# Edge sums of a graph network: from one running sum per step, all stored, to three tile accumulators at register offsets, each tile stored once

## The chip, the core and the metric

The kernel runs on one core of a Trainium2 chip. The core has five engines with an instruction queue each: TensorE (PE, matrix products into PSUM), VectorE (DVE), ScalarE (ACT), GpSimd (POOL) and SyncE (SP, which here only issues transfers), and 16 DMA engines that all queues share. The metric is device time in microseconds from the launch to the last store.

## The reference, cut to what matters

There are 6250 nodes with 256 features and 200000 edges, sorted by their target node. A graph layer, a linear attention and a mixture of eight experts are added to x:

```
xn  = layernorm(x)
weight = einsum('rb,bio->rio', w_comp, bases)            # 32 relations from 8 bases, 256 x 256
msg = (xn @ weight)[src, rel_type] * norm                # one message for each edge
gnn = relu(segment_sum(msg, dst))                        # the edge sums
x1  = x + gnn + linear_attention_block(xn)
out = x1 + experts(layernorm(x1))                        # 8 experts of three layers, soft weights
```

By linearity the kernel sums, for each node and each basis, the gathered xn rows of its edges with weight `w_comp[rel, basis] * norm`, and multiplies the sums with the bases afterwards.

## The kernel before, in words

**Tiles, groups, steps.** The nodes form 49 tiles of 128 (`TILES`), a tile 8 groups of 16 nodes (`TGROUPS`, `GN`). The edges stand in chunks of 128; a step is one chunk taken for one group, and there are 1968 steps: 123 iterations (`ITERS`) of 16 (`UN`). A group has one step or several in a row. The order of the tiles is found at the start, on the chip.

**One step.** POOL gathers the 128 rows of xn of the chunk into a ring slot (L834, `steps`), with 8 rows of lead. PE multiplies the ring slot with a selection matrix of 128 edges x (16 nodes x 8 bases) in two matmuls (`step_mm`, through the helper `mm` at L1873) into PSUM, 256 values a partition. The selection matrix of four steps is made by one DVE instruction (L1440, `selm`). DVE adds the step's PSUM to the sum of the step before (L1486):

```
dve.scalar_tensor_tensor(acc[:, k % ACCR, :], acc[:, (k - 1) % ACCR, :], keepc[:, k:k + 1],
                         PS[:, a:a + C], ALU.mult, ALU.add
                         ).then_inc(sem("acc_done"), 1)
```

`keepc` is 1 where a step has the group of the step before, else 0, so that the sum restarts; it is made for 16 steps at a time by a DVE comparison (L1449) of neighbours in `grow`, the group of each step. The DVE instruction runs in pairs of steps (`pair`), and PE's step s waits for the sum of step s - 2 (two pairs of PSUM slots). SP stores four steps' sums at a time, whether or not a group has ended (`keep_steps`, L590), into `step_sums` in DRAM, 512 KB.

**A tile's sums.** When all of a tile's steps are behind, SP loads the last step of each of its 8 groups (`load_agg`, L616 to L620): 8 row numbers into registers, then 8 transfers of 128 KB. ACT copies them into the order that the combine wants (`agg_order`, L1028 to L1032, two halves a tile), and PE multiplies them with the bases (the combine, L2076). The row numbers are computed once, by DVE in iteration 16 (`last_steps`, L1555 to L1571), stored to `last_steps` and loaded as one row (`last_row`).

**The stages.** The start (0 to 108 us) sorts out steps, edge fields and norms: group numbers `gint` go to DRAM (`gflat`, L549) and come back as `grow` in each partition; the types of the edges go out in four parts (`keep_types`, L554). Iterations 0 to 16 (the first stage) carry the projections of all tiles for the attention. Iterations 17 to 23 (`FORE` = 7, the middle iterations) carry the attention's rest for the first tiles. Then come eleven blocks of 9 iterations (`BLK`): each carries the experts of one block's four tiles, the combine and the attention of the next one's. A tail of experts without steps ends it. Within an iteration every engine has a list written by hand of what stands at which step; SP's has stores, types, tiles, queries, and expert weights in this order. The expert weights are loaded again for each block (`split_in`, `w_zero`, `w_one`).

**Other lines named later.** The gather's wait for a ring slot is an instruction of its own ahead of it on POOL (`wait_apart`). L1009 is an ACT result of the attention; L1053 and L619 hold register work of ACT and SP; L1220 loads and asserts a flag on DVE.

Of the kernel before, what the change touches and what calls it, by code (L numbers as in the profile page):

```python
# [4 lines left out]
F32 = mybir.dt.float32  # L5
# [8 lines left out]
P = 128  # L14
# [22 lines left out]
SUP = 4  # L37
# [22 lines left out]
ACCR = UN  # L60
# [20 lines left out]
FORE_BANKS = 3  # L81

# [64 lines left out]
def gps_layer(nc, x, src, dst, etype, eweight, bases, w_comp, Wq, Wk, Wv, Wm, W1, W2, g1, b1, g2, b2,  # L147
              Wr, br, fW1, fb1, fg1, fbe1, fm1, fv1, fW2, fb2, fg2, fbe2, fm2, fv2, Wo, bo, out):
    ctx = ExitStack()
    with ctx:  # L150
# [22 lines left out]
        stepD = nc.dram_tensor("step_sums", [ITERS * UN + 1, P, C], F32).ap()  # L173
        lastD = nc.dram_tensor("last_steps", [4 * P, 1], I32).ap()
# [10 lines left out]
        group_no = sb("group_no", [P, 4])  # L185
# [11 lines left out]
        last_row = sb("last_row", [1, 4 * P], I32)  # L197
# [18 lines left out]
        relhot_at = (RING + ACCR) * C + 5 * BATCH * P  # L216
        fo_in = [t[:, 4 * EW:5 * EW].rearrange("p (k n) -> p k n", k=KH) for t in (w_zero, w_one)]

        def carver(name, words):
# [3 lines left out]
            def carve(n, at=None):  # L223
# [7 lines left out]
        GROWS = SPAD + 2  # L231
        carve = carver("steps", RING * C + ACCR * C + 6 * BATCH * P + 5 * SPAD // 2 + GROWS + UN * GN + UN * BASES + UN +
                       SETS * UN)
        ring = carve(RING * C).rearrange("p (r n) -> p r n", r=RING)
        acc = carve(ACCR * C).rearrange("p (r n) -> p r n", r=ACCR)
        selm = carve(NB * BATCH * P).rearrange("p (u s n b) -> p u s n b", u=NB, s=BATCH, b=BASES)
        relb = carve(BATCH * P)
        carve(BATCH * P)
        t0 = (RING + ACCR) * C + 6 * BATCH * P
        table = carve(2 * SPAD).rearrange("p (f s) -> p f s", f=2)  # L240
        places = carve(SPAD // 2).bitcast(BF16)
        grow = carve(GROWS).bitcast(I32)
# [9 lines left out]
        lnst = carve((LT + 1) * 6, (RING + ACCR) * C).rearrange("p (t n) -> p t n", n=6)  # L252
        lnmv = carve(TILES * 2, (RING + ACCR) * C + 128).rearrange("p (t n) -> p t n", n=2)
        lnv, lnsq, lny, lnt, lnu, lnw_, lnb = (carve(TILES, (RING + ACCR) * C + 256 + 64 * n) for n in range(7))
# [7 lines left out]
        FEED = 15 * SUP * C  # L262
# [5 lines left out]
        at_words = ffn(8 * C)  # L268
        at_in = at_words.rearrange("p (h g n) -> p h g n", h=KH, g=8)
        at_nodes = at_words.rearrange("p (h n b) -> p h b n", h=KH, b=BASES)  # L270
        agg = ffn(8 * C).rearrange("p (h b n) -> p h b n", h=KH, b=BASES)
# [3 lines left out]
            over(n, [KH, SUP * P], "feed", (11 + i) * SUP * C)  # L275
# [20 lines left out]
        last_junk = m1_carve(SPAD // 2).bitcast(BF16)  # L296
# [29 lines left out]
        s_pick = carve_s(3 * TILES).rearrange("p (a n) -> p a n", a=3)  # L326
        assert so[0] <= 11400
        so[0] = 11400
        bnrow = carve_s(10 * P)[0:2 * EXPERTS, :].rearrange("p (v n) -> p v n", v=10)
        bnt = carve_s(4 * P)[0:2 * EXPERTS, :].rearrange("p (v n) -> p v n", v=4)  # L330
        bnd = carve_s(2 * P)[0:2 * EXPERTS, :].rearrange("p (l n) -> p l n", l=2)
# [57 lines left out]
        last_n, last_at, last_off, last_pad = (sb(n, [P, 4]) for n in ("last_n", "last_at", "last_off", "last_pad"))  # L389
        last_i = sb("last_i", [P, 4], I32)  # L390
# [25 lines left out]
        def wait_apart(eng, name, value):  # L416
# [14 lines left out]
                    "b_agg", "b_xt", "x_high", "f_h1", "f_h2", "r_exp"),  # L431
# [43 lines left out]
        def _(sp):  # L475
# [25 lines left out]
            sp.dma_start(stepD[ITERS * UN, :, :], zrow[:, 0:C]).then_inc(sem("setup_out"), 16)  # L501
# [42 lines left out]
            with nc.allow_non_contiguous_dma(reason="one word per chunk"):  # L544
                sp.wait_ge(sem("gint_ready"), 1)
                sp.dma_start(gflat.rearrange("(j p) a -> p (j a)", p=P), gint[:, :],
                             allow_slow_non_contiguous=True).then_inc(sem("grow_in"), 16)
            sp.wait_ge(sem("grow_in"), 16)
            sp.dma_start(grow[:, 1:SPAD + 1], gflat.rearrange("s a -> a s").to_broadcast([P, SPAD])  # L549
                         ).then_inc(sem("grow_in"), 16)  # L550
# [15 lines left out]
            for q in range(1, 4):  # L566
                keep_types(q)
            sp.wait_ge(sem("sel_ready"), LEAD)
# [12 lines left out]
            sp.wait_ge(sem("setup_out"), 16)  # L581

            tregs = [sp.alloc_register(f"tile{k}") for k in range(2 * SUP + 1)]
            lregs = [sp.alloc_register(f"last{k}") for k in range(8)]
# [63 lines left out]

            def m1_it(it):

                for k in range(UN):
                    if k % BATCH == BATCH - 1:
                        keep_steps(it, k)
                    if k == 13:
# [12 lines left out]
            def fore_its(tiles):  # L667

                for step in range(FORE * UN):
                    i, k = divmod(step, UN)  # L670
                    it = FORE_AT + i
                    if k % BATCH == BATCH - 1:
                        keep_steps(it, k)
# [1578 lines left out]
```

## Time and profile before

| | |
|---|---|
| median of 3 runs | 3306.75 us (3302.28 to 3309.79) |
| profiled execution | 3307.76 us, span 3306.0 us |
| mean granted clock of TensorE | 0.971 |
| busy share of the span | PE 88%, DVE 68%, POOL 60%, ACT 30% |
| moved by DMA | 852.69 MB, 258 GB/s |

The profiled execution is one run, recorded by the hardware profiler; its time is the span and 1.76 us around it. A busy share is a mean over stages that have different limits. Matmuls are pipelined, and an engine counts as busy only for its instructions, not for register work, waits or the issuing of transfers. Idle time is put down to what released the engine at its end.

### The profile page before, as it was taken

The numbers are of one execution on the slowest core, as the hardware profiler recorded it, in microseconds if no ns is written. First come the engines' busy times: TensorE is split into PE (matmuls) and PEld (weight loads), VectorE is DVE, ScalarE is ACT, GpSimd is POOL, SyncE is SP. The second block draws the span as 40 slices with busy tenths as digits, with TensorE's granted clock in tenths as the row PEclk, the third lists the DMA queues.
The fourth block names the chain that finished last, engine by engine and source line by source line (L and its number), as shares of the span: only waits on it lengthen the run. The fifth ranks groups of instructions, "written<-read, shape, count | busy, mean of one in ns | idle before, by whom it ended". The sixth has DMA issues, their size and how long they took to land.

```text
span 3306.0 us, 58721 instructions
## 1 busy us (share of the span) xinstructions
PE 2923.3 (88%) x17948; PEld 2564.0 (78%) x17948; DVE 2244.5 (68%) x5973; ACT 996.5 (30%) x1688; POOL 1968.7 (60%) x2003
## 2 busy tenths in 40 slices
PE   0899995889899999998998998899989999999888
PEld 0688885878788778787877887788878878788778
DVE  7577767676776766767767777677766776667623
ACT  2333331222233232322322333323323323232244
POOL 2566665566666766656666666666666676666500
PEclk9999997889999999999999999999999999999999
DMA  9899997778888888887877888878878888887744
GB/s 260 281 322 322 318 308 224 219 249 271 257 273 258 256 271 249 270 263 245 276 249 242 276 259 257 263 242 277 266 246 259 255 274 275 250 258 253 246 142 137
DMA packets 638064, 852.69 MB, mean 258 GB/s; under 512 B 63579, under 2 KB 515497, under 8 KB 637607
## 3 DMA queue, kind: packets, MB, share of 16 engines
q1 hardware_dynamic: 495087, 536.50, 50.0%
q0 software_dynamic: 95776, 262.27, 26.9%
q10 hardware_dynamic: 46872, 50.02, 4.5%
q8 instruction: 147, 2.41, 0.3%
q14 instruction: 182, 1.49, 0.1%
HBM read 542.52 MB, written 314.58 MB: 259 GB/s over the span
## 4 chain that ended last, share of the span: by engine, by line
PE 56%; DVE 14%; DMA 13%; issue 9%; SPq 3%; POOL 2%; ACT 2%; ACTq 1%; DVEq 0%; POOLq 0%; PEld 0%; PEldq 0%
PE PS L1873 55%; DMA steps<-normed_nodes,steps 8%; DVE steps L1486 5%; POOL steps L834 2%; DMA step_sums<-steps 2%; DMA feed<-in_L_ffn_W_dram 1%; DVE steps L1440 1%; DVE h_low L1140 1%; SPq L620 1%; DVE feed L1140 1%; PE PS L1943 1%; ACT mixbuf L1009 1%; DVE mixbuf L1140 1%; DVE feed L1794 1%; DMA feed<-step_sums 0%
## 5 line engine op out<-in xcount | busy, mean ns | idle before, releaser
L834 POOL DMA_INDIRECT steps<-normed_nodes,steps x1968 | 1950.0, 991 | 1103.5 <-PE PS L1873 625.9
L1486 DVE SCALAR_TENSOR_TENSOR steps<-steps,PS 128x256 f32<-128x256 f32 x1968 | 941.9, 479 | 693.9 <-PE PS L1873 647.5
L1873 PE MATMUL PS<-steps 128*128 128x128 f32 x7872 | 1154.2, 282 | 204.3 <-DMA steps<-normed_nodes,steps 102.9
L1873 PEld LDWEIGHTS PS<-steps 128*128 128x128 f32 x7872 | 1061.9, 195 | 295.8 <-issue 146.9
L1025 ACT ACTIVATE feed<-PS,bnc 128x512 f32<-128x512 f32 (+1 forms) x416 | 306.1, 750 | 267.1 <-PE PS L1873 263.7
L1873 PE MATMUL PS<-bases_s,feed 128*128 128x256 f32 x1568 | 373.8, 382 | 5.8 <-ACT feed L1032 3.3
L1440 DVE TENSOR_TENSOR steps<-steps 128x512 f32<-128x512 f32 x495 | 330.9, 689 | 4.7
L1024 ACT ACTIVATE h_high<-PS,bnc 128x512 fp32r<-128x512 f32 (+1 forms) x208 | 156.6, 753 | 568.0 <-PE PS L1873 558.3
L1873 PEld LDWEIGHTS PS<-bases_s,feed 128*128 128x128 f32 x1568 | 291.0, 191 | 44.5 <-ACT feed L1032 3.6
L1873 PE MATMUL PS<-w_one,feed 128*128 128x256 f32 (+1 forms) x980 | 287.3, 425 | 3.3 <-issue 3.3
L1032 ACT COPY feed<-feed 128x1024 f32<-128x1024 f32 x98 | 204.5, 2088 | 158.2 <-DMA feed<-step_sums 145.7
L1794 DVE SCALAR_TENSOR_TENSOR feed<-PS,rw,feed 128x256 f32<-128x256 f32 x392 | 171.4, 478 | 112.2 <-PE PS L1873 111.5
L1873 PE MATMUL PS<-h_high,split_in 128*128 128x512 f32 (+1 forms) x832 | 241.0, 412 | 6.3 <-ACT feed L1025 6.3
L1873 PE MATMUL PS<-x1t_high,split_in 128*128 128x512 f32 (+1 forms) x832 | 246.4, 420 | 0.0
L1873 PEld LDWEIGHTS PS<-w_one,feed 128*128 128x128 f32 x980 | 172.7, 192 | 41.1 <-issue 28.0
L1873 PE MATMUL PS<-w_zero,feed 128*128 128x256 f32 x784 | 195.1, 383 | 6.0 <-DVE feed L1140 3.6
L1873 PEld LDWEIGHTS PS<-h_high,split_in 128*128 128x128 f32 x832 | 145.4, 194 | 28.7 <-ACT feed L1025 7.8
L1873 PEld LDWEIGHTS PS<-feed,w_one 128*128 128x128 f32 x1176 | 147.8, 193 | 23.7 <-issue 23.7
L1873 PEld LDWEIGHTS PS<-x1t_high,split_in 128*128 128x128 f32 x832 | 150.2, 200 | 16.5
L1873 PE MATMUL PS<-h_low,split_in 128*128 128x512 f32 (+1 forms) x416 | 146.3, 414 | 17.0 <-DVE h_low L1140 12.8
L1140 DVE TENSOR_TENSOR h_low<-feed,h_high 128x512 fp32r<-128x512 f32 (+1 forms) x208 | 128.7, 654 | 45.8 <-ACT feed L1025 45.8
L1873 PE MATMUL PS<-feed,w_one 128*128 128x128 f32 x1176 | 156.1, 276 | 0.0
(229 smaller groups left out, 2720.6 us busy)
## 6 DMA issues: line engine op xcount, KB each, us to landing
step_sums<-steps SPq DMA_DIRECT2D x492, 512.0 KB
split_in<-expert_split SPq DMA_DIRECT2D x104, 1024.0 KB, 8.3
feed<-step_sums SPq DMA_DIRECT2D x392, 128.0 KB
steps<-step_types SPq DMA_DIRECT2D x126, 256.0 KB
steps<-normed_nodes,steps POOLq DMA_INDIRECT x1968
w_zero<-in_L_ffn_Wo_dram SPq DMA_DIRECT2D x52, 256.0 KB
w_one<-in_L_ffn_Wo_dram SPq DMA_DIRECT2D x52, 256.0 KB
mixbuf<-mix_hidden SPq DMA_DIRECT2D x50, 256.0 KB
```

Of the source, the lines that this page charges most:

```text
L620: sp.dma_start(at_in[:, :, g, :], stepD[bass.ds(t, 1), :, :].rearrange("a p (h n) -> p (a h) n", h=KH)).then_inc(sem("at_in"), 16)
L834: pool.indirect_dma_start(out=ring[:, k, :], out_offset=None, in_=xnD, in_offset=bass.IndirectOffsetOnAxis(ap=idxc[:, u, k:k + 1], axis=0) ...
L1009: act.activation(ht[:, :, :].rearrange("p k n -> p (k n)"), hsum[:, :, :].rearrange("p k n -> p (k n)"), ACT.Relu).then_inc(sem("m2_h"), 1)
L1024: act.activation(h1_high[:, k, 0:w], bank(b0 + k, 0, w), ACT.Relu, bias=bias, scale=scale)
L1025: act.activation(o[:, k, 0:w], bank(b0 + k, 0, w), ACT.Relu, bias=bias, scale=scale).then_inc(sem(f"f_h{s}"), 1)
L1032: act.copy(agg[:, h, :, :], at_nodes[:, h, :, :]).then_inc(sem("b_agg"), 1)
L1140: return dve.tensor_tensor(o, a, b, op)
L1440: dve.tensor_tensor(selm[:, q, :, :, :], hot[:, s, :].unsqueeze(3).to_broadcast([P, BATCH, GN, BASES]), coef[:, s, :].unsqueeze(2).to_broa ...
L1486: dve.scalar_tensor_tensor(acc[:, k % ACCR, :], acc[:, (k - 1) % ACCR, :], keepc[:, k:k + 1], PS[:, a:a + C], ALU.mult, ALU.add).then_inc( ...
L1794: dve.scalar_tensor_tensor(oacc[:, j, :], o_part(j), rw[:, EXPERTS * j + e:EXPERTS * j + e + 1], oacc[:, j, :], ALU.mult, ALU.add).then_in ...
L1873: return pe.matmul(o, a, b, start=start, stop=stop)
L1943: last = pe.transpose(o[:, h * P:(h + 1) * P], frm[:, h * P:(h + 1) * P], ident[:, :])
```

## The change

- **The accumulator.** `acc` (a slot a step) is replaced by `sums`, three accumulators of 2048 words a partition (1 MB each, `SLOTS`, `TW`), one for each tile in turn. A step's sum is made in place: 16 runs of 16 words, at an offset that a DVE register gives (tile slot and group). DVE loads 16 such registers at the end of each iteration (`take_places`).
- **The store.** SP's store of four steps becomes a store of one tile's 1 MB to `tileD`, with a condition: it moves data only where the four steps end a tile. SP loads 12 registers an iteration (`windows`: tile, slot, condition) from a row that it loads itself (`load_info`).
- **The load.** `load_agg` is one transfer of 1 MB straight into `agg`; it waits for the combine before (`b_mm`), and is issued at step 13 instead of 7. ACT's `agg_order` goes, and PE's combine waits for `at_in`. The selection matrix has bases outside and nodes inside.
- **The tables.** `last_steps`, `lastD` and `last_row` go. In the start, group numbers take the tile's rank in (`ranked_groups`), go to `gflat`, come back 16 to a partition with a neighbour on either side (three loads), and 13 DVE instructions make keeps and places (`step_places`), which are stored; keeps are broadcast to all partitions as a bf16 table, and `keeps` becomes a copy of 16 of them. The accumulators are cleared by two transfers of 1 and 2 MB. `keep_types(3)` moves behind the store of the group numbers.
- **The gather.** POOL's wait for the ring slot is put on the gather itself.
- **Bases.** ACT issues their loads after the sums of the start instead of before, since their place holds working rows until then.

```diff
+            def ranked_groups():
+                link(dve.memset(sg[:, 0:1], -1))
+                link(dve.memset(sg[:, UN + 1:UN + 2], DUMP))
+                link(tt(cmp_b[:, :, :], cmp_a[:, :, :], every(s_less, SB), ALU.mult))
+                link(dve.tensor_reduce(rk_step[:, :], cmp_b[:, :, :], AX.X, ALU.add))
+                tt(gint[:, :], gbase[:, 0, 0:SB], rk_step[:, :], ALU.add).then_inc(sem("gint_ready"), 1)
...
+            for q in range(1, 3):
                 keep_types(q)
+                sp.dma_start(gflat.rearrange("(j p) a -> p (j a)", p=P), gint[:, :],
+                             allow_slow_non_contiguous=True).then_inc(sem("group_in"), 16)
+                keep_types(3)
+                sp.wait_ge(sem("group_in"), 16)
+                by_it = gflat.rearrange("(p k) a -> p (k a)", k=UN)
+                sp.dma_start(sg[:, 1:UN + 1], by_it).then_inc(sem("group_in"), 16)
+                sp.dma_start(sg[1:P, 0:1], by_it[0:P - 1, UN - 1:UN]).then_inc(sem("group_in"), 16)
+                sp.dma_start(sg[0:P - 1, UN + 1:UN + 2], by_it[1:P, 0:1]).then_inc(sem("group_in"), 16)
...
+            sp.wait_ge(sem("places_ready"), 2)
+            sp.dma_start(keepD, sg_keep[:, :]).then_inc(sem("group_in"), 16)
+            sp.dma_start(infoD, sg_info[:, :]).then_inc(sem("group_in"), 16)
+            sp.wait_ge(sem("group_in"), 96)
+            sp.dma_start(keept, keepD.rearrange("p (a k) -> a (p k)", a=1).to_broadcast([P, SPAD])
+                         ).then_inc(sem("group_in"), 16)
+            load_info(0, 0)
+            sp.dma_start(*clear(SLOTS - 1, SLOTS)).then_inc(sem("group_in"), 16)
...
+            sp.dma_start(*clear(0, SLOTS - 1)).then_inc(sem("cleared"), 16)
...
+            def windows(it, u):
+                wait_apart(sp, "info_in", 16 * (it + 1))
+                sp.load(wregs, info[0:1, u, UN:INFO])
+                load_info(it + 1, (u + 1) % INFOS)
...
             def keep_steps(it, k):
                 q = k // BATCH
+                tile = sp.snap(wregs[q], min_val=0, max_val=TILES - 1)
+                place = sp.snap(wregs[NB + q], min_val=0, max_val=SLOTS - 1)
+                done = sp.snap(wregs[2 * NB + q], min_val=0, max_val=1)
                 wait_apart(sp, "acc_done", it * UN + k + 1 + ALEAD)
-                sp.dma_start(stepD[bass.ds(it * UN + q * BATCH, BATCH), :, :].rearrange("s p n -> p s n"),
-                             acc[:, q * BATCH:(q + 1) * BATCH, :]).then_inc(sem(f"step_out{q}"), 16)
+                sp.dma_start(tileD[bass.ds(tile, 1), :, :].rearrange("a p n -> p a n"),
+                             sums_of[:, bass.ds(place, 1), :], cond=(done > 0)).then_inc(sem(f"step_out{q}"), 16)
...
-            def load_agg(b, j, tile):
-                sp.load(lregs, last_row[0:1, bass.ds(tile * TGROUPS, TGROUPS)])
-                wait_apart(sp, "b_agg", LEAD + KH * (at(b) + j))
-                for g in range(8):
-                    t = sp.snap(lregs[g], min_val=0, max_val=ITERS * UN)
-                    sp.dma_start(at_in[:, :, g, :], stepD[bass.ds(t, 1), :, :].rearrange("a p (h n) -> p (a h) n", h=KH)
-                                 ).then_inc(sem("at_in"), 16)
+            def load_agg(b, j):
+                wait_apart(sp, "b_mm", LEAD + at(b) + j)
+                sp.dma_start(agg_words.unsqueeze(1), tileD[bass.ds(at(b) + j, 1), :, :].rearrange("a p n -> p a n")
+                             ).then_inc(sem("at_in"), 16)
...
-                    wait_apart(pool, "mm_done", it * UN + k + 1 + RING - LEAD_ROWS)
+                    pool.wait_ge(sem("mm_done"), it * UN + k + 1 + RING - LEAD_ROWS)
...
-            def agg_order(b, j, h):
-                if h == 0:
-                    act.wait_ge(sem("at_in"), 128 * (AT[b] + j + 1))
-                    act.wait_ge(sem("b_mm"), LEAD + AT[b] + j)
-                act.copy(agg[:, h, :, :], at_nodes[:, h, :, :]).then_inc(sem("b_agg"), 1)
...
+            def take_places(it):
+                dve.wait_ge(sem("info_in"), 16 * (it + 1))
+                dve.load(sregs, info[0:1, it % INFOS, 0:UN])
...
                 for k in (2 * p, 2 * p + 1):
                     dve.wait_ge(sem("acc_done"), it * UN + k + ALEAD)
                     if k % BATCH == 0:
                         dve.wait_ge(sem(f"step_out{k // BATCH}"), DLEAD + 16 * it)
                     a = slot(k)
-                    dve.scalar_tensor_tensor(acc[:, k % ACCR, :], acc[:, (k - 1) % ACCR, :], keepc[:, k:k + 1],
-                                             PS[:, a:a + C], ALU.mult, ALU.add
+                    at = dve.snap(sregs[k], min_val=0, max_val=(SLOTS - 1) * TB + TGROUPS - 1)
+                    own = sums_at[:, bass.ds(at, KH * BASES, step=TGROUPS), :]
+                    dve.scalar_tensor_tensor(own, own, keepc[:, k:k + 1],
+                                             PS[:, a:a + C].rearrange("p (x n) -> p x n", n=GN), ALU.mult, ALU.add
                                              ).then_inc(sem("acc_done"), 1)
...
                 if p == 7:
                     dve.wait_ge(sem("acc_done"), it * UN + UN + ALEAD)
                     keeps(it + 1)
+                    take_places(it + 1)
...
-            def last_steps():
...
-                pe.wait_ge(sem("b_agg"), LEAD + KH * (AT[b] + j + 1))
+                pe.wait_ge(sem("at_in"), 16 * (AT[b] + j + 1))
```

## Rows read from the trace of the kernel before

**Rows 1.** The page of the whole run: engines, DMA packets, issues.

```profile
PE 2923.3 (88%) x17948; PEld 2564.0 (78%) x17948; DVE 2244.5 (68%) x5973; ACT 996.5 (30%) x1688; POOL 1968.7 (60%) x2003
...
DMA packets 638064, 852.69 MB, mean 258 GB/s; under 512 B 63579, under 2 KB 515497, under 8 KB 637607
...
step_sums<-steps SPq DMA_DIRECT2D x492, 512.0 KB
```

**Rows 2.** Windows: first stage, one block; span, busy by engine, clock, DMA, GB/s.

```profile
134.90:443.00 308.10, 300.53 (x2211) 260.20 (x2210) 216.07 (x507) 106.08 (x325) 208.22 (x209) 1.00 0.97 321
1368.00:1590.60 222.60, 205.47 (x1242) 179.89 (x1241) 157.12 (x418) 66.82 (x95) 142.18 (x144) 0.98 0.82 259
```

**Rows 3.** PE's waits over the run by releaser: us, times, longest.

```profile
PE PS L1873 <- DMA steps<-normed_nodes,steps: 102.9, 56, 5.0
PE PS L1873 <- DVE steps L1486: 81.5, 101, 9.0
...
PE PS L1873 <- ACT mixbuf L1009: 17.1, 19, 2.9
```

**Rows 4.** Windows of four iterations, columns PE, PEld, DVE, ACT, POOL as above.

```profile
1769.53:1792.69 23.16, 19.36 (x109) 16.54 (x108) 17.61 (x52) 3.93 (x7) 15.22 (x17) 0.93 0.81 263
1816.31:1838.45 22.14, 20.81 (x129) 17.61 (x127) 18.84 (x56) 8.21 (x11) 15.11 (x15) 1.00 0.80 242
1864.93:1892.25 27.32, 26.82 (x161) 23.79 (x159) 17.93 (x49) 5.18 (x9) 16.91 (x17) 1.00 0.85 253
1892.25:1912.94 20.69, 18.36 (x118) 15.95 (x118) 18.42 (x53) 8.55 (x14) 15.19 (x16) 1.00 0.89 284
```

**Rows 5.** Timeline: start, us, instruction; in brackets idle before and its releaser.

```profile
1787.49 0.95 PE L1873 MATMUL PS<-steps 128*128 128x128 f32 x4 [3.69 <-DMA steps<-normed_nodes,steps]
...
1911.91 1.00 DVE L1486 SCALAR_TENSOR_TENSOR steps<-steps,PS 128x256 f32<-128x256 f32 x2 [1.05 <-PE PS L1873]
```

**Rows 6.** Chain of waits before 1787.49: start, us, what.

```profile
1779.35 8.10 DMA steps<-normed_nodes,steps
```

**Rows 7.** Groups by line: count, busy us, mean ns, idle before and releasers.

```profile
L834 POOL DMA_INDIRECT steps<-normed_nodes,steps x1968 | 1950.0, 991 | 1103.5 <-PE PS L1873 625.9 <-issue 443.4 <-PEq L1925 29.7
L1486 DVE SCALAR_TENSOR_TENSOR steps<-steps,PS 128x256 f32<-128x256 f32 x1968 | 941.9, 479 | 693.9 <-PE PS L1873 647.5 <-issue 3.6 <-DVE lnr L1140 0.3
L1440 DVE TENSOR_TENSOR steps<-steps 128x512 f32<-128x512 f32 x495 | 330.9, 689 | 4.7
L1032 ACT COPY feed<-feed 128x1024 f32<-128x1024 f32 x98 | 204.5, 2088 | 158.2 <-DMA feed<-step_sums 145.7 <-PE PS L1873 12.5
L1449 DVE TENSOR_TENSOR steps<-steps 128x16 f32<-128x16 int32 x124 | 21.9, 177 | 3.9
L1558 DVE TENSOR_SCALAR_CACHE_REDUCE feed<-steps,group_no 128x2048 bf16<-128x2048 int32 x4 | 9.4, 2344 | 0.1
```

**Rows 8.** Register instructions by line: ns min/median/max, first and last start.

```profile
L1220 DVEq TENSOR_LOAD <-flag x1: 544/544/544, 23.4 to 23.4; - x1
L1220 DVEq FUSED_REGOPS  x1: 222/222/222, 24.0 to 24.0; - x1
...
L619 SPq FUSED_REGOPS  x392: 44/44/56, 562.3 to 3177.3; - x196
...
L1053 ACTq TENSOR_LOAD <-order x26: 693/1030/2347, 905.0 to 3247.1; - x26
```

**Rows 9.** SP's waits: the group numbers at the start.

```profile
SPq L549 <- DMA step_groups<-gint: 12.2, 1, 12.2
```

**Rows 10.** Timeline of the start: SP's issues of the types, PE's first step.

```profile
84.62 4.28 SPq L554 DMA_DIRECT2D step_types<-steps  x3
...
108.29 1.19 PE L1873 MATMUL PS<-steps 128*128 128x128 f32 x4 [4.08 <-DMA steps<-normed_nodes,steps]
```

**Rows 11.** DMA issues by tensor: count, KB each, median us to landing.

```profile
split_in<-expert_split SPq DMA_DIRECT2D x104, 1024.0 KB, 8.3
...
step_sums<-zrow SPq DMA_DIRECT2D x1, 128.0 KB, 5.9
```

More of the change, by code:

```diff
@@ L59 @@
 RING = UN
-ACCR = UN
+SLOTS = 3
+TW = KH * BASES * P
+TB = TW // GN
+INFO = UN + 3 * NB
 BLK = 9
@@ L81 @@
 FORE_BANKS = 3
+INFOS = 3
+assert BLK % INFOS == 0
 def fore_at(n):
@@ L565, in _, with load_info @@
             load_types(0)
-            for q in range(1, 4):
+            for q in range(1, 3):
                 keep_types(q)
+            with nc.allow_non_contiguous_dma(reason="one word per step"):
+                sp.wait_ge(sem("gint_ready"), 1)
+                sp.dma_start(gflat.rearrange("(j p) a -> p (j a)", p=P), gint[:, :],
[6 more added lines that the diff above has]
+                sp.dma_start(sg[0:P - 1, UN + 1:UN + 2], by_it[1:P, 0:1]).then_inc(sem("group_in"), 16)
+            def load_info(it, u):
+                sp.dma_start(info[0:1, u, :], infoD[bass.ds(it, 1), :]).then_inc(sem("info_in"), 16)
+            sp.wait_ge(sem("places_ready"), 2)
[6 more added lines that the diff above has]
+            sp.dma_start(*clear(SLOTS - 1, SLOTS)).then_inc(sem("group_in"), 16)
+            sp.wait_ge(sem("fld_tp"), LEAD + SB)
+            for q in range(4):
+                sp.wait_ge(sem(f"rels_out{q}"), 16)
+            sp.dma_start(*clear(0, SLOTS - 1)).then_inc(sem("cleared"), 16)
             sp.wait_ge(sem("sel_ready"), LEAD)
@@ L651, in m1_it @@
                 for k in range(UN):
+                    if k == 0:
+                        windows(it, it % INFOS)
                     if k % BATCH == BATCH - 1:
@@ L671, in fore_its @@
                     it = FORE_AT + i
+                    if k == 0:
+                        windows(it, it % INFOS)
                     if k % BATCH == BATCH - 1:
@@ L706, in block_its @@
                         it = it0 + i
+                        if k == 0:
+                            windows(it, (BLOCK_ONE + i) % INFOS)
                         if k % BATCH == BATCH - 1:
@@ L720, in block_its @@
                         kept(it0 if it0 is not None else ITERS)
-                        load_agg(b, 0, tiles[0])
-                    if prep and i in LOAD_IT[1:size(b)] and k == 7:
+                        load_agg(b, 0)
+                    if prep and i in LOAD_IT[1:size(b)] and k == 13:
                         if it0 is not None:
                             kept(it0 + i)
-                        load_agg(b, LOAD_IT.index(i), tiles[LOAD_IT.index(i)])
+                        load_agg(b, LOAD_IT.index(i))
                     for e in range(EXPERTS):
@@ L741, in _ @@
             for k in range(UN):
+                if k == 0:
+                    windows(it, it % INFOS)
                 if k % BATCH == BATCH - 1:
@@ L752, in _ @@
                     load_hidden(0, first)
-                    sp.wait_ge(sem("gint_ready"), 2)
-                    with nc.allow_non_contiguous_dma(reason="one word per group"):
-                        sp.dma_start(lastD.rearrange("(j p) a -> p (j a)", p=P), last_i[:, :],
-                                     allow_slow_non_contiguous=True).then_inc(sem("grow_in"), 16)
             fore_its(tiles_from(0, FORE_TILES + 1))
@@ L1320, in _ @@
             link(dve.tensor_scalar(s_pick[:, 1, :], ident[:, 0:TILES], new_col[:, 0:1], None, ALU.mult))
-            dve.tensor_scalar(s_pick[:, 2, :], ident[:, 0:TILES], rk_gap[:, 0:1], None, ALU.mult
+            link(dve.tensor_scalar(s_pick[:, 2, :], ident[:, 0:TILES], rk_gap[:, 0:1], None, ALU.mult))
+            link(dve.tensor_scalar(rk_rank[:, :], rk_col[:, :], float(TGROUPS), None, ALU.mult))
+            dve.tensor_scalar(s_pick[:, 3, :], ident[:, 0:TILES], rk_rank[:, 0:1], None, ALU.mult
                               ).then_inc(sem("count_ready"), 1)
             dve.wait_ge(sem("count_sum"), 3)
-            seq, new, gap = (bank(2, 2 * P + n * TILES, 2 * P + (n + 1) * TILES) for n in range(3))
+            seq, new, gap, far = (bank(2, 2 * P + n * TILES, 2 * P + (n + 1) * TILES) for n in range(4))
             link(dve.tensor_copy(s_new, new))
@@ L1448, in keeps @@
             def keeps(it):
-                dve.tensor_tensor(keepc, grow[:, bass.ds(it * UN + 1, UN)], grow[:, bass.ds(it * UN, UN)], ALU.is_equal
-                                  ).then_inc(sem("keepc_ready"), 1)
+                dve.tensor_copy(keepc, keept[:, bass.ds(it * UN, UN)]).then_inc(sem("keepc_ready"), 1)
+            sregs = [dve.alloc_register(f"step{k}") for k in range(UN)]
+            def take_places(it):
+                dve.wait_ge(sem("info_in"), 16 * (it + 1))
+                dve.load(sregs, info[0:1, it % INFOS, 0:UN])
             dve.wait_ge(sem("w_in"), 16 * 18)
@@ L1466, in _ @@
             rel_hot(1)
[L1467 to L1468 removed]
+            dve.wait_ge(sem("group_in"), 128)
             keeps(0)
+            take_places(0)
             dve.wait_ge(sem("table_cp"), LEAD + SB)
[L1471 to L1473 removed]
             dve.sem_inc(sem("acc_done"), ALEAD)
@@ L1480, in pair @@
                     dve.wait_ge(sem("keepc_ready"), it + 1)
+                if it == 0 and p == 3:
+                    dve.wait_ge(sem("cleared"), 16)
                 for k in (2 * p, 2 * p + 1):
@@ L1590, in _ @@
                 behind(it, p)
-                if p == 4:
-                    last_steps()
             mlink = Chain(dve, "mix_chain")
```

157 lines of the change are left out of this document (70 added, 87 removed).

## The prediction

> **What bounds the kernel now.** The page comes first. TensorE (PE) is busy for 88% of the span [rows 1], so the most that can be won is its idle time and whatever it loses to a low clock. Next come the windows by stage [rows 2]. The first stage (iterations 0 to 16, all tiles projected while edges are summed) is full: 300.53 of 308.10 us busy at clock 1.00, with DMA at 0.97, so nothing that merely relieves the DMA engines can shorten it. In a block of nine iterations PE is idle for some 17 us of 222.60, and the granted clock is 0.98 [rows 2]. The waits then say what ended PE's idle time: 102.9 us gathered rows that had not landed, 81.5 us the accumulating step on VectorE (DVE), 17.1 us one ScalarE (ACT) result [rows 3].
>
> Last I cut a block into iterations [rows 4]. They differ much: one has 26.82 us of PE work in 27.32, the next but one 20.69 us with PE at 18.36 and DVE at 18.42. In that light kind DVE waits only once, for 1.05 us [rows 5]: DVE sets its length. The gather waits fall where PE runs through its 8 rows of lead faster than POOL issues rows: one such row was issued at 1779.35 and landed 8.10 us later [rows 6], and PE stood 3.69 us for it [rows 5]. The iteration of that wait shows a granted clock of 0.93 (a mean of TensorE's two levels, 1.2 and 2.4 GHz), those without one 1.00 [rows 4].
>
> **The change, part by part.** The sum is made against the profiled execution, 3307.76 us (span 3306.0, 1.76 us around it), which lies 1.0 us above the median of the three runs; I don't correct for that.
>
> *Stores and loads of step sums.* Now 492 stores of 512 KB carry every running sum, 258 MB of 853 MB [rows 1]; the change writes 49 tiles of 1 MB, 51 MB. Loads stay 51 MB but come as one transfer with 8 KB rows instead of eight with 512 B runs. A quarter of all bytes goes, and far more of the packets. What it shortens is the flight of a gathered row: 8.10 us in the case above, and that wait of 3.69 us would vanish with a flight of 4.4 us. Bounds: 0 (if split weights, expert weights and the gathers themselves are what crowd the engines) and 102.9 us [rows 3]. I take 75, because the first stage, where there are no gather waits in spite of DMA at 0.97 [rows 2], shows that light PE iterations and not bytes alone make them; with POOL issuing one row each 1.2 us or so (991 ns [rows 7] and a gap of 443.4 us over 1968 rows) some must stay. The clock comes back with them: 0.98 against 1.00 in a block [rows 2] is 2% of 222.6, 4.4 us, over eleven blocks 49; bounds 0 and 49, I take 15.
>
> *ACT's reordering of loaded sums* goes: 98 copies of 2088 ns [rows 7]. ACT is far from full, so only copies that stand in front of something count: PE's 17.1 us behind L1009 [rows 3]; between 0 and 17, I take 10. The combine of a tile now reads the loaded buffer itself, so a load must wait for the combine before it; it is issued at step 13, the combine wants it at step 8 of the next iteration or later, 11 steps or some 17 us, and a 1 MB transfer lands in 8.3 us [rows 11]. That cover is 8 us deep; without it each of 49 tiles would pay. Cost 0.
>
> *DVE's step.* The sum is the same scalar_tensor_tensor on 256 elements (479 ns [rows 7]), in place, 16 runs of 16 elements; I charge nothing for the runs, since the selection that writes 512 elements in runs of 8 values takes 689 ns, less for an element than the step [rows 7]. New is its address: a register instruction ahead of each of 1968 steps, and it holds the wait, so the step no longer stands ready in the queue. The fused register instruction took 44 ns on SP for the like arithmetic and 222 ns on DVE, once, in a comparison [rows 8]; with the hand-over I take 0.15 us. In a pair of steps the first one's is hidden under whatever DVE still runs, the second one's isn't, since it waits for the first step. So 8 x 0.15 = 1.2 us an iteration. Then 16 registers are loaded at the end of each. One register took 544 ns on DVE, four took 693 to 2347 ns on ACT, 1030 in the median [rows 8]; for sixteen I take 1.7, of which the last step (479 ns) and the keep copy (177 ns, as the comparison it replaces, L1449 [rows 7]) can cover 0.7: 1.0 exposed. Together 2.2 us. This lies on the path where DVE is the bound, the light iteration above and one like 1816.31 (18.84 of 22.14 [rows 4]), two in each of eleven blocks, 22 in all: 48 us. In the other 101, DVE waits for PE several us (647.5 in all [rows 7]); I take 0.15 each, 15 us. Sum 63. Bounds: 10 (all hidden but the light ones at half a us) and 178 (both steps exposed at 0.25 and a load of 2.35 at 1.7 is 5.7 us: 125 in the 22 light ones, 33 in the three kinds with DVE above 17 us, 20 in the rest).
>
> *last_steps* goes from DVE: four counts over 2048 elements, 2344 ns each, with small ones behind them; PE stood 9.0 us for the step queued after them, once [rows 3, 7]. 9 us won, and SP's load of the first queries, queued behind that step, comes earlier too. Bounds 6 and 13.
>
> *The start.* Now PE's first step runs at 108.29 [rows 10]. In the changed kernel DVE may start its main loop only after: group numbers stored (SP reaches that behind two type stores, about two thirds into the x3 group that starts at 84.62 [rows 10], so 87.9), 12.2 us of landing as now [rows 9], 100; three loads back, one of them two columns' worth of single words; thirteen small DVE instructions at 177 ns [rows 7], some beside the transfers, 2.4; the store of places and keeps, 5.9 for the nearest store; the broadcast, the place row and 1 MB of zeros, 8.3; the register load, 0.54 [rows 8, 11]. Without the three loads that ends at 117 and 1.5 for issuing makes 119. For the loads: 254 words that go as 2048 words went take 1.5 us, at 128 words an engine in 12.2 us one engine alone would take 24; I take the middle, 12. So about 131 and, as the first xn tiles are now queued behind the places and 3 MB of zeros, 133: 25 us lost. Bounds 10 and 38.
>
> Here a rule of the Trainium skill speaks against the change: DMA: Bandwidth & Descriptors, in the section on why a DMA increments its semaphore by 16, says that a transfer runs on as many engines as divide its outer size, and that 127 partitions give one. By that rule both columns go through one engine, and the start costs 37 instead of 25; no row of before shows a transfer of 127 rows, so it stands as a rival.
>
> *The rest.* The merged wait at the gather: POOL's gaps put down to its own issue are 443.4 us in all [rows 7], 0.23 us a row, and POOL stands for 625.9 us behind PE beside it; a shorter gap only helps where a row is late already, which the first term holds: 0. SP loads twelve registers and a place row each iteration but loses eight issues a tile and waits most of its time for DVE: 0. Selection and keeps do the same elements: 0 [rows 7]. A false store on SP still passes its queue, with nothing behind it in haste.
>
> Sum: -75 -15 -10 +63 -9 +25 = -21, so 3287 us.
>
> **Rivals.**
>
> *DVE becomes the bound (slower).* For it: the light iterations have no room (18.42 of 20.69 with one wait) and two more kinds stand at 18.84 of 22.14 and 17.61 of 23.16 [rows 4]; a register instruction that holds a wait empties DVE's queue. Against: the heavy kind has DVE at 17.93 in 27.32 [rows 4]. At the upper bound, 178 instead of 63, it ends at 3402; it decides once the cost passes 84 us, with 15 for the others about 3.1 us in each of the 22.
>
> *The start goes through one engine*: 3287 + 12 = 3299. For it the slow 2048 words (12.2 us [rows 9]); against it, nothing but that they are only 254.
>
> *Waits move.* Gathers land in time, but PE then stands for DVE's step in the same places, as 81.5 us already do [rows 3]: with a quarter of the 90 us of rows and clock back it is 3309, no change to be told, with half 3332.
>
> *More than summed*: gathers and clock freed whole, DVE at its lower bound: -103 -49 -17 +10 -9 +25 = -143, 3165.
>
> **How the numbers follow.** Forecast (3250 to 3300) 0.36; one engine at the start 0.16, mostly still faster; more than summed (below 3250) 0.10; waits move 0.12; DVE bound (above 3315) 0.26. A measurement here tells 0.2%, 6.6 us, from no change. Faster: 0.36 + 0.11 + 0.10 + 0.02 = 0.59; within: 0.03 + 0.05 = 0.08; slower: 0.02 + 0.05 + 0.26 = 0.33. The range leaves out the far ends of the two large cases, about 0.07 below 3205 and 0.13 above 3365. The forecast's own range is 3250 to 3300.
>
> **What would show it.** Right: the gather's share of PE's idle time falls under 40 us; DMA in the blocks falls from 0.82 to near 0.6; the heavy iterations shorten by half a us to two, the light ones lengthen by 1 to 3 us with DVE never waiting; PE's first step comes at 120 to 145; the 9.0 us stand is gone. Wrong: PE's idle time behind DVE's step grows from 81.5 to beyond 150, or first-stage iterations grow past 24 us, or two steps of a pair stand more than 0.8 us apart.

## The result and the profile after

The changed kernel takes 3373.7 us (3368.9 to 3375.6, 4 runs) against 3304.5 for the kernel before (4 runs): ratio 1.0209, interval 1.0185 to 1.0233, 69 us slower. The forecast was 3287, with 3205 to 3365 as its range.

The page of the changed kernel, with the counterparts of the lines of [rows 1]:

```profile
PE 2932.6 (87%) x17948; PEld 2556.2 (76%) x17948; DVE 2250.9 (67%) x5971; ACT 801.2 (24%) x1590; POOL 1962.2 (58%) x2002
...
DMA packets 289140, 648.58 MB, mean 192 GB/s; under 512 B 51426, under 2 KB 154032, under 8 KB 276269
```

A quarter of the bytes and over half of the packets are gone, ACT has lost its 98 copies, and no engine is busier by more than 10 us. What has grown is idle time. PE's waits, and one of DVE's, over the run (us, times, longest), the counterparts of [rows 3]:

```profile
DVE steps L1547 <- DVE steps L1547: 172.0, 1010, 0.6
PE PS L1915 <- DVE steps L1547: 171.6, 224, 5.0
...
PE PS L1985 <- DMA feed<-in_x_dram: 32.1, 1, 32.1
...
PE PS L1915 <- ACT mixbuf L1042: 29.2, 38, 4.1
PE PS L1915 <- DMA steps<-normed_nodes,steps: 29.2, 20, 4.2
```

The wait for gathered rows fell by 74 us, where the prediction took 75. The wait for DVE's step grew by 90, the wait for ACT's result by 12, and DVE shows a wait that it didn't have: for its own step before, 1010 times. The windows of the same block and the same four iterations as in [rows 2] and [rows 4], in that order:

```profile
1394.96:1624.16 229.20, 208.58 (x1242) 181.57 (x1241) 157.58 (x418) 50.79 (x88) 142.24 (x145) 0.98 0.58 188
1806.44:1828.30 21.86, 19.43 (x117) 16.29 (x116) 17.62 (x52) 5.43 (x10) 16.06 (x17) 1.00 0.66 212
1852.96:1878.91 25.95, 22.75 (x128) 18.76 (x126) 18.99 (x56) 6.75 (x11) 15.86 (x17) 0.93 0.60 193
1904.34:1931.86 27.52, 26.64 (x161) 23.65 (x159) 18.14 (x48) 4.71 (x8) 16.80 (x18) 1.00 0.66 220
1931.86:1955.64 23.78, 20.09 (x118) 17.21 (x118) 18.79 (x52) 6.66 (x13) 14.64 (x16) 0.93 0.51 156
```

DMA in the block fell from 0.82 to 0.58. The first iteration has its clock back (0.93 to 1.00) and is 1.3 us shorter. The second and the light one are 3.8 and 3.1 us longer, and now it is their granted clock that stands at 0.93: the low clock went with the waits to other iterations. The heavy one hardly moved.

What DVE does at a step is in the register instructions (ns min, median, max) and in the timeline of the light iteration, with DVE's rows first:

```profile
L1545 DVEq FUSED_REGOPS  x1968: 78/78/78, 139.4 to 3209.6; - x197
...
L1509 DVEq TENSOR_LOAD <-info x123: 1095/1099/1130, 132.2 to 3187.2; - x123
```

```profile
1931.86 0.39 DVE L1502 CAST steps<-steps 128x16 f32<-128x16 bf16 x1
1933.14 0.48 DVE L1676 SCALAR_TENSOR_TENSOR feed<-mixbuf,lnr 128x256 f32<-128x256 f32 x1 [0.89 <-issue]
...
1935.36 0.48 DVE L1547 SCALAR_TENSOR_TENSOR steps<-steps,PS 128x256 f32 x1 [0.16 <-issue]
1936.00 0.48 DVE L1547 SCALAR_TENSOR_TENSOR steps<-steps,PS 128x256 f32 x1 [0.16 <-DVE steps L1547]
...
1939.12 0.79 PE L1915 MATMUL PS<-steps 128*128 128x128 f32 x4 [1.36 <-DVE steps L1547]
```

Behind the keep copy DVE stands 0.89 us for the register load. The second step of each pair starts 0.16 us after the first one's end, where before a pair ran as one piece of 1.00 us [rows 5]; with eight pairs that is 1.3 us, together 2.2 an iteration. PE, which has two pairs of PSUM slots, stands behind DVE's step four times in this iteration, 4.0 us in all; the last row of the fence is the longest of these waits.

**Where the time went.** The copy of the keeps ends each iteration on DVE in both kernels (L1449, L1502); cut at its starts, the profiled executions divide so (us):

| | before | after | e1 | e4 |
|---|---|---|---|---|
| start, to the first copy | 107.1 | 132.6 | 132.9 | 131.6 |
| first stage, 17 iterations | 420.4 | 411.0 | 402.9 | 405.4 |
| 7 middle iterations | 182.5 | 182.5 | 170.8 | 170.1 |
| 99 iterations of eleven blocks | 2426.6 | 2484.1 | 2351.7 | 2361.2 |
| tail | 169.4 | 161.9 | 166.0 | 162.4 |

The start lost 25.5 us, iteration 16 alone won 11.4 (without it the first stage is 2 us longer), and the blocks lost 57.5.

### The profile page after: what moved, and what is told of

It reads as the page before. It is cut to its first block, busy times and chain, and to the rows that moved or that the text cites. A ratio compares the mean times of both kernels' runs of the same rounds, so it can differ in the third digit from the quotient of the medians.

```text
span 3372.1 us, 59275 instructions
## 1 busy us (share of the span) xinstructions
PE 2932.6 (87%) x17948; PEld 2556.2 (76%) x17948; DVE 2250.9 (67%) x5971; ACT 801.2 (24%) x1590; POOL 1962.2 (58%) x2002
## 4 chain that ended last, share of the span: by engine, by line
PE 56%; DVE 23%; issue 8%; DMA 4%; DVEq 4%; ACT 2%; POOL 1%; ACTq 1%; SPq 0%
PE PS L1915 55%; DVE steps L1547 9%; DMA steps<-normed_nodes,steps 3%; DVE steps L1493 2%; DVEq L1545 2%; DVEq L1509 2%; DVE h_low L1163 1%; DVE feed L1836 1%; DVE feed L1163 1%; DVE mixbuf L1163 1%; ACT mixbuf L1042 1%; PE PS L1985 1%; DVE lnr L1163 1%; POOL steps L867 1%; DMA step_groups<-gint 1%
## 5 line engine op out<-in xcount | busy, mean ns | idle before, releaser
L1547 DVE SCALAR_TENSOR_TENSOR steps<-steps,PS 128x256 f32 x1968 | 942.4, 479 | 712.6 <-PE PS L1915 518.6
L1915 PE MATMUL PS<-steps 128*128 128x128 f32 x7872 | 1156.7, 282 | 204.9 <-DVE steps L1547 171.6
L1915 PE MATMUL PS<-x1t_high,split_in 128*128 128x512 f32 (+1 forms) x832 | 238.6, 409 | 0.0
L1915 PE MATMUL PS<-h_low,split_in 128*128 128x512 f32 (+1 forms) x416 | 150.5, 420 | 34.1 <-DVE h_low L1163 27.9
L1915 PEld LDWEIGHTS PS<-w_zero,feed 128*128 128x128 f32 x784 | 139.6, 192 | 18.0 <-issue 4.6
```

The costliest lines, as they stand in the source:

```text
L1547: dve.scalar_tensor_tensor(own, own, keepc[:, k:k + 1], PS[:, a:a + C].rearrange("p (x n) -> p x n", n=GN), ALU.mult, ALU.add).then_inc(se ...
L1915: return pe.matmul(o, a, b, start=start, stop=stop)
```

## The experiments

Theory 1 was that DVE's register work took the time; rivals were the other new things on DVE's path, and, for the 74 us of gathered rows, what had freed them. Times below are medians; a ratio is against runs of the kernel before on the same chip, with its 95% interval.

**e1: places fixed when the kernel is built.**

```diff
-                dve.load(sregs, info[0:1, it % INFOS, 0:UN])
...
-                    at = dve.snap(sregs[k], min_val=0, max_val=(SLOTS - 1) * TB + TGROUPS - 1)
+                    at = (SLOTS - 1) * TB + k % TGROUPS
...
-                             sums_of[:, bass.ds(place, 1), :], cond=(done > 0)).then_inc(sem(f"step_out{q}"), 16)
+                             sums_of[:, 0:1, :], cond=(done > 0)).then_inc(sem(f"step_out{q}"), 16)
```

> The changed kernel with the accumulator's place fixed when the kernel is built (slot 2, group k mod 8): no register load and no register instruction ahead of DVE's 1968 steps; stores read slot 0. The sums are not the tiles' any more; the work is the same. Theory 1 (DVE's register work: 1.0 us of idle for the load and 8 x 0.17 us behind the second steps, 2.3 us an iteration, eats the 74 us that the gathers gave back and 57 more): PE's wait for DVE's step falls from 171.6 to about 80, gather waits stay under 45, the clock of the light iterations comes back, time about 3255 (3235 to 3280). Rival (the in-place sum in 16 runs, the cast of the keeps, the selection's layout or the single load of a tile cost it): 3350 or more, PE's wait for the step above 140.

3227.4 us, ratio 0.9776 (0.9742 to 0.9810): 146 us below the changed kernel, and below the range that theory 1 gave. PE's wait for DVE's step is at 81.3, as expected; the gather waits are 48.5, where under 45 was expected. The two waits, and the window of the light iteration:

```profile
PE PS L1913 <- DVE steps L1545: 81.3, 108, 4.6
PE PS L1913 <- DMA steps<-normed_nodes,steps: 48.5, 40, 3.0
```

```profile
1852.69:1873.18 20.49, 18.09 (x118) 16.03 (x118) 18.37 (x53) 6.42 (x13) 15.05 (x16) 1.00 0.58 175
```

The in-place sum, the cast, the new selection and the single load are all still there, so none of them is the cost. Over the span PE's idle time is 91 us less than in the changed kernel and its busy time 57 (2876.1 against 2932.6). The granted clock rose from 0.973 to 0.982; by that ratio alone the busy time would fall by some 27 us (an estimate from these figures), so what made the rest of the 57 stays open.

**e2: the load alone taken out.**

```diff
-                dve.load(sregs, info[0:1, it % INFOS, 0:UN])
+                if it == 0:
+                    dve.load(sregs, info[0:1, it % INFOS, 0:UN])
```

> The changed kernel with the 16 place registers loaded once, before iteration 0; the register instruction ahead of each step stays; stores read slot 0. The sums are not the tiles' any more. Theory 1: only the load's 1.0 of 2.3 us an iteration goes, so some 4 tenths of what e1 wins: about 3320 (3300 to 3340), DVE's idle time behind its own step stays at 172. Rival that the load alone is the cost (a stall of a whole us at one place): as fast as e1. Rival of e1 (neither matters): 3360 to 3375.

3310.9 us, ratio 1.0022 (1.0005 to 1.0039): 63 us below the changed kernel, 43% of e1's gain, and DVE's wait for its own step stays:

```profile
DVE steps L1547 <- DVE steps L1547: 166.7, 1001, 0.5
```

That is as theory 1 had it; the load is not the whole cost.

**e3: the wait put on the step instead of on its register instruction.**

```diff
-                dve.wait_ge(sem("mm_done"), it * UN + 2 * p + 2 + RING)
...
-                    dve.wait_ge(sem("acc_done"), it * UN + k + ALEAD)
+                    done = ("acc_done", it * UN + k + ALEAD)
+                    if k % 2 == 0:
+                        dve.wait_ge(sem(done[0]), done[1])
+                        done = ("mm_done", it * UN + 2 * p + 2 + RING)
...
-                                             ).then_inc(sem("acc_done"), 1)
+                                             )._wait_ge(sem(done[0]), done[1]).then_inc(sem("acc_done"), 1)
```

> The changed kernel, all of it, but the wait for the step before (second of a pair) and for the matmul (first of a pair) sits on the step itself and not on the register instruction ahead of it, so that the address is ready when the wait ends. Theory 1: DVE's idle time behind its own step falls from 172 to under 60 us, and the time by 5 to 6 tenths of e1's gain: about 3310 (3290 to 3335). Rival (the 0.17 us is the dispatch of a step after any semaphore, and the register instruction is not in it): 172 stays, 3365 to 3375.

3287.2 us, ratio 0.9949 (0.9935 to 0.9963): 86 us below the changed kernel (59% of e1's gain, a little below the range expected) and already faster than the kernel before.

```profile
PE PS L1917 <- DVE steps L1549: 109.3, 154, 4.6
...
DVE steps L1549 <- DVE steps L1549: 4.9, 30, 0.2
```

The 172 us went to 4.9 with the same 1968 register instructions in the stream: what had cost was not that they run (78 ns) but that they held the wait, so that each ran after it. The two parts add up: 63 us for the load (e2) and 86 for the wait, against e1's 146.

**e4: e3 and the load moved ahead of the last pair, into a second set of registers.**

```diff
-            sregs = [dve.alloc_register(f"step{k}") for k in range(UN)]
+            sregs = [[dve.alloc_register(f"step{n}_{k}") for k in range(UN)] for n in range(2)]
...
                 if p == 7:
                     select(it + 1, 1)
                     select(it + 1, 2)
+                    take_places(it + 1)
...
                     keeps(it + 1)
-                    take_places(it + 1)
```

> e3, and the 16 registers of the next iteration loaded into a second set before the last pair of steps, behind two selections of 0.69 us each, instead of after the keep copy. All of the computation is there. Theory 1: nearly as fast as e1: 3270 (3245 to 3300), so faster than the kernel before. Rival (a load stalls DVE wherever it stands): as e3, within 15 us of it.

3239.7 us, ratio 0.9811 (0.9789 to 0.9833), a little below the range expected. The light iteration, its window and DVE's first rows in it:

```profile
1857.51:1878.00 20.49, 18.09 (x118) 16.03 (x118) 18.46 (x52) 6.41 (x13) 14.41 (x16) 1.00 0.57 176
```

```profile
1857.51 0.30 DVE L1502 CAST steps<-steps 128x16 f32<-128x16 bf16 x1
1857.62 0.48 DVE L1678 SCALAR_TENSOR_TENSOR feed<-mixbuf,lnr 128x256 f32<-128x256 f32 x1
...
1859.76 1.00 DVE L1549 SCALAR_TENSOR_TENSOR steps<-steps,PS 128x256 f32 x2
```

The 0.89 us are gone and a pair is one piece of 1.00 us again, though a load still takes 1.10 us (median 1101 ns): it runs while DVE works off two selections. So it depends on where a load stands whether it stalls DVE. This version does the whole computation and beats both kernels; run again (e10) it took 3245.4.

> The kernel of e4 once more, beside e9 on one chip: 3232 to 3246, 1.7 to 2.1% below the kernel before.

Ratio 0.9823 (0.9803 to 0.9842).

**e5: e4 with the clears out of SP's way at the start.**

```diff
-            sp.dma_start(*clear(SLOTS - 1, SLOTS)).then_inc(sem("group_in"), 16)
...
-            sp.dma_start(*clear(0, SLOTS - 1)).then_inc(sem("cleared"), 16)
...
             for t in range(M1_BUFS):
                 load_m1(t)
+            sp.dma_start(*clear(0, 1)).then_inc(sem("cleared"), 16)
...
+            link(dve.memset(sums[:, (SLOTS - 1) * TW:SLOTS * TW], 0.0))
             step_places()
...
+            link(dve.memset(sums[:, (SLOTS - 2) * TW:(SLOTS - 1) * TW], 0.0))
             rel_hot(1)
...
```

> e4 with the clears of the accumulators taken out of SP's way at the start: the third and second accumulator are set to zero by DVE while it stands for the group numbers, the first one by a transfer of 1 MB behind the first loads of the projections. All of the computation is there. If PE's first step, at 132 us, stands behind 3 MB of zeros in SP's queue: first step at 116 to 124 and the time 8 to 15 us below e4's, 3225 to 3232. Rival (the way of the group numbers out and back, 18.3 us and 3.4, sets it): 130 to 133, time as e4's 3240.

3243.0 us, ratio 0.9827 (0.9798 to 0.9855). The start won some 8 us: PE's first step runs at 124.93 instead of e4's 132.57, the first copy of the keeps at 123.9 instead of 131.6, and PE's wait for the first rows of x is 22.6 us instead of 30.7. The end doesn't show it: the time lies where the rival had it, and not at 3225 to 3232. The blocks of this execution are 11.4 us longer than in e4's, and two executions of e4 itself differ by 19 us in span (3230.8, 3249.6). Whether the 8 us reach the end is neither shown nor excluded.

**e6: e4 with the old stores' bytes put back as traffic.**

```diff
+                sp.dma_start(spareD[bass.ds(it * UN + q * BATCH, BATCH), :, :].rearrange("s p n -> p s n"),
+                             zrow[:, 0:C].unsqueeze(1).to_broadcast([P, BATCH, C])).then_inc(sem("spare_out"), 16)
...
```

> e4 with the stores of before put back as traffic: at each four steps 512 KB of zeros go to DRAM in runs of 1 KB, beside the tile stores; nothing waits for them. Theory A (bytes and packets in the engines make gathered rows late): PE's wait for gathered rows rises from 36.7 to 80 or more and the time to 3290 (3270 to 3320), near the kernel before and its start's 25 us. Rival B (rows came earlier for another reason, the wait merged into the gather above all): waits stay under 50, time under 3255.

3350.3 us, ratio 1.0143 (1.0103 to 1.0184): 110 us above e4, far outside theory A's range, while the row that was to show it rose less than A asked:

```profile
DMA packets 548922, 906.61 MB, mean 271 GB/s; under 512 B 59298, under 2 KB 413808, under 8 KB 536045
```

```profile
PE PS L1917 <- DVE steps L1549: 95.5, 116, 4.7
PE PS L1917 <- DMA steps<-normed_nodes,steps: 36.7, 40, 3.0
```

```profile
PE PS L1921 <- DVE steps L1553: 113.9, 110, 4.7
PE PS L1921 <- DMA steps<-normed_nodes,steps: 58.3, 48, 4.0
```

(The second fence is e4, the third e6.) The added stores cost much more than the wait for gathered rows says: of e4's and e6's difference in span, 119 us, 22 are that wait, 75 all of PE's idle time, and 44 PE's busy time (2880.9 to 2924.4, while the clock went from 0.981 to 0.970). The first stage, which has no gather waits in either, is 26 us longer (405.4 to 431.3): there ACT waited for the expert weights that SP loads 74.4 us instead of 25.2, and DVE for what ACT makes of them 36.7 instead of 6.5. Other transfers than the gathers came late. The edit adds 492 issues to SP's queue as well as bytes, and no run takes the two apart. With the tile stores beside them the bytes are 54 MB more than in the kernel before, so 110 us is not what the change took away; it should be less, which no run shows.

**e7: the registers on the kernel before.**

```diff
...
-                    dve.scalar_tensor_tensor(acc[:, k % ACCR, :], acc[:, (k - 1) % ACCR, :], keepc[:, k:k + 1],
+                    at = dve.snap(sregs[k], min_val=0, max_val=UN - 1)
+                    own = acc[:, bass.ds(at, 1), :].rearrange("p a n -> p (a n)")
+                    dve.scalar_tensor_tensor(own, acc[:, (k - 1) % ACCR, :], keepc[:, k:k + 1],
...
                     keeps(it + 1)
+                    dve.load(sregs, slots[0:1, 0:UN])
```

> The kernel before, with the ring slot of DVE's sum given by a register as in the change: 16 registers loaded at the end of each iteration, a register instruction ahead of each step; the values are the old slots, all of the computation is there. Between e1 and the changed kernel the same work costs 146 us. If that cost is DVE's alone and adds up: 3450. If PE's waits for gathered rows and for DVE's step overlap in the kernel before, so that each hides the other: 3360 to 3410, with gather waits well under 102.9. Rival of the register theory: 3305 to 3330.

3401.1 us, ratio 1.0302 (1.0264 to 1.0340): the register work alone costs 94 us here, not 146.

```profile
PE PS L1881 <- DVE steps L1493: 169.7, 209, 9.7
PE PS L1881 <- DMA steps<-normed_nodes,steps: 44.3, 28, 3.8
```

The gather wait fell from 102.9 [rows 3] to 44.3 with no byte saved and the code of POOL's wait unchanged: PE, held up by DVE, comes later to the rows. The two waits hide each other, as the second of the three cases had it.

**e8: the ring wait on the kernel before.**

```diff
-                    wait_apart(pool, "mm_done", it * UN + k + 1 + RING - LEAD_ROWS)
+                    pool.wait_ge(sem("mm_done"), it * UN + k + 1 + RING - LEAD_ROWS)
```

> The kernel before with one edit of the change alone: POOL's wait for the ring slot on the gather itself and no instruction of its own. By the prediction 0: 3300 to 3309, gather waits 95 to 110. If the merged wait is what lets rows come earlier (rival B of e6): POOL's gaps put down to issue fall from 443 to under 380, gather waits under 70, time 3275 or less.

3278.0 us, ratio 0.9923 (0.9898 to 0.9948): 26 to 29 us from one line, against the 0 of the prediction. PE's wait for rows, and POOL's row in the lines, the counterpart of that in [rows 7]:

```profile
PE PS L1873 <- DMA steps<-normed_nodes,steps: 81.3, 44, 4.4
```

```profile
L834 POOL DMA_INDIRECT steps<-normed_nodes,steps x1968 | 1944.2, 988 | 1094.0 <-PE PS L1873 699.0 <-issue 357.8 <-PEq L1925 29.6
```

Gaps put down to issue fell from 443.4 to 357.8, and PE's wait for rows from 102.9 to 81.3. The gaps are where the rival had them; the wait (under 70) and the time (3275 or less) fall short of its figures, so the merged wait is one cause of earlier rows and not the only one.

**e9: e4 with that wait in an instruction of its own again**, the reverse edit.

> e4 with the gather's wait for its ring slot in an instruction of its own again, as in the kernel before. The merged wait alone made the kernel before 26 us faster (e8). If it is worth the same here: e4's time and 20 to 30 us, PE's wait for gathered rows 50 or more. If freer DMA engines have made the rows early enough without it: within 8 us of e4, gather waits at 30 to 45.

3272.9 us, ratio 0.9911 (0.9894 to 0.9929), against 3245.4 for e4 beside it: 27.5 us. PE's wait for gathered rows in e9, then in e4 run again (e10):

```profile
PE PS L1917 <- DMA steps<-normed_nodes,steps: 60.0, 37, 4.6
```

```profile
PE PS L1917 <- DMA steps<-normed_nodes,steps: 38.5, 30, 3.4
```

POOL's gaps put down to issue are 419.0 against 357.5. It is about the same price as in e8, so fewer bytes did not make the merged wait unneeded.

## Why the prediction was wrong

The step that failed is the size of DVE's step: the sum took 63 us for it, and the difference between e1 and the changed kernel is 146; on the kernel before the same work costs 94 (e7). Its parts for one iteration were nearly right: 1.0 us for the load (0.89 measured in the light iteration) and 8 x 0.15 for the pairs (8 x 0.16). The two kinds that it called bound by DVE were sized too low but not far off: 48 taken, 62 measured (33.7 in the light iteration and 27.9 in the first of a block, over eleven blocks). What failed is what it took for the other 101 iterations, "I take 0.15 each, 15 us". Between e1 and the changed kernel the other seven kinds of the blocks lost 71 us, the middle iterations 12 and the first stage 8: 91 us, 0.9 each. There DVE's slack is a sum over the iteration, but the delay falls at each pair, and PE's matmuls of a pair wait until the pair two before it has been summed (at step s PE waits for s - 2 sums, the last of which is that of step s - 3). The trace bears that out: cut at the same copies, PE's wait for DVE's step in the changed kernel exceeds e1's by some 38 us in the two kinds and by some 45 in the other seven. The term also counted waits alone, while 57 of the 148 us between the two spans are PE's busy time. The rival "DVE becomes the bound" had the direction and the turning point (84 us, which 146 and 94 both pass), and its chance of 0.26 was the second largest; it too looked for the cost in the 22 iterations, where less than half of it fell.

Point by point:

- **Gathered rows and clock, -75 and -15.** That the wait fell by 74 where 75 stood is luck. It fell by 59 in e7 with no byte saved, since PE was only delayed, and in e8 by 22 from the merged wait alone; with the delay cured and the wait apart again (e9) it is 60.0, a fall of 43. The clock came back only once the delay was cured: 0.971 before, 0.973 in the changed kernel, 0.982 in e1, 0.981 in e4. e6 shows that added stores cost time, and the time is no sum of waits. From 69 us in all, less 146 for the registers, less 25.5 for the start, plus 11.4 for iteration 16 and 27 for the ring wait, some -64 are left for rows, clock and ACT together, where -100 stood. With e7's 94 for the registers it would be -12: the parts hide each other, and what rows, clock and ACT gave stays open between the two.
- **ACT, -10.** Not won while DVE is late: PE's wait for the attention's result was 29.2 instead of 17.1. In e4 it is 12.7.
- **The merged wait, 0.** Wrong by 27 us (e8, e9). The prediction argued that a shorter gap helps only where a row is late, which the first term would hold; but the first term was worked from bytes, and the gap is a cause of its own.
- **last_steps, -9.** Iteration 16 is 11.4 us shorter, inside the bounds of 6 and 13.
- **The start, +25.** PE's first step moved from 108.29 to 133.57, 25.3 us. That the sum fits is luck: the parts were off and cancelled. The chain of the changed kernel's start (start, us, what):

```profile
86.89 18.34 DMA step_groups<-gint
...
105.96 3.44 DMA sg<-step_groups
...
112.19 2.14 DMA step_places<-sg_info
...
116.71 5.63 SPq L566
...
124.24 8.65 DMA feed<-in_x_dram
```

The group numbers took 18.3 us and not 12.2, the three loads 3.4 and not 12, the tables 2.1 and not 5.9; and the load of the first rows of x was issued at 124.24, behind 3 MB of zeros and a type load whose issue took 5.63 us, and landed at 132.9. Behind the group numbers SP's queue now has the last store of types, whose issue took 13.3 us; whether that is what slowed them no run shows. The rival of one engine for the loads had a price of 24 us, scaled from the 2048 words; measured, the last of the three loads, single words on 127 rows, was there 3.4 us after its issue. The Trainium skill, DMA: Bandwidth & Descriptors, in the section on why a DMA increments its semaphore by 16, gives a transfer of 127 partitions one engine. The trace agrees: the packet records of the two loads show the words of each in a single series, one every 6 ns and 0.75 us from the first to the last, as one engine would send them. So the rule was no obstacle; the price was wrong, and one engine costs little at this size.

- **The signs.** One of those that were to show it wrong came: PE's idle time behind DVE's step passed 150 (171.6). Pairs came apart, but their steps start 0.64 us from each other and not more than 0.8. Of those that were to show it right, the gather wait (29.2), DMA in the block (0.58), PE's first step and the end of the 9.0 us stand came. The heavy iteration didn't shorten (27.32 to 27.52), and in the light one, 3.1 us longer, DVE did wait for PE: there each engine waits for the other, and DVE alone doesn't set the length.

## What to carry to other kernels

An address from a register costs little if its instruction can run early: put the wait on the instruction that needs the data, not on the register instruction ahead of it, and load registers while the engine still has work queued. Together that was 134 us of 3374 (e4). An engine's mean slack over an iteration is no cover for a delay at a hand-over two pairs deep; look at how far ahead the engine on the other side may run at that place. And try a change's small edits alone: a wait on the gather itself was worth some 27 us both with and without the rest.

## What was not expected of the hardware

A load of 16 registers took DVE 1.10 us each time, about twice one register's 544 ns [rows 8], and did not hold up work already queued. A separate wait instruction ahead of a gather cost POOL some 0.04 us a row in its mean gap (85.6 us over 1968 rows), and the kernel some 27 us. Adding 258 MB of stores, with nothing waiting for them before the kernel's end, lengthened even the stage without gather waits by 26 us in 405.
